# Two state-space layers: layer 1's first projections moved into layer 0's end, softplus in halves within the scans, B rows by transposes

**Profiler page.** One profiled execution on the slowest core, in us unless ns is written; L12 is line 12 of the kernel. 1 busy time (PEld: TensorE's weight loads), 2 busy tenths in 40 slices (PEclk: granted clock), 3 DMA queues, 4 the chain that ended last, 5 costly groups with the idle time before them and its releaser, 6 DMA issues. The chain is left out here.

```text
span 829.7 us, 8837 instructions
## 1 busy us (share of the span) xinstructions
PE 674.1 (81%) x2947; PEld 396.1 (48%) x2947; DVE 595.0 (72%) x793; ACT 489.3 (59%) x898; POOL 444.9 (54%) x248
## 2 busy tenths in 40 slices
PE   4836766688699999999887599999999961599993
PEld 2334444432354455545422355454545451488883
DVE  6795665474789989898564789989898859653331
ACT  3552432476987787878367988777768542122321
POOL 1235654001698787777501588777778714035536
PEclk9966788596699999999998599999999965699997
DMA  5000000001023322222001032322223171012213
GB/s 181 0 3 1 1 0 0 1 3 54 28 99 89 88 83 85 88 87 92 26 2 56 25 93 86 89 87 83 86 88 85 43 280 51 2 13 27 24 17 27
DMA packets 30332, 47.14 MB, mean 57 GB/s; under 512 B 3512, under 2 KB 12104, under 8 KB 29776
## 3 DMA queue, kind: packets, MB, share of 16 engines
q1 hardware_dynamic: 25600, 44.45, 17.2%
q0 software_dynamic: 4688, 2.13, 2.9%
HBM read 42.07 MB, written 4.49 MB: 56 GB/s over the span
## 5 line engine op out<-in xcount | busy, mean ns | idle before, releaser
L1067 PE MATMUL ps<-hc_all,ident 128*128 128x512 f32 x512 | 238.2, 602 | 6.5 <-DVE y_sb L1508 2.7
L465 POOL TENSOR_TENSOR hc_all<-hs_all,c_row 128x1024 f32<-128x1024 f32 x88 | 207.2, 2363 | 38.6 <-DVE hs_all L1534 38.5
L1534 DVE TENSOR_TENSOR_SCAN hs_all<-da,ps 128x1024 f32<-128x1024 f32 x88 | 198.6, 2272 | 25.7 <-PE ps L1099 17.5
L758 ACT ACTIVATE da<-big,a_neg 128x511 f32<-128x511 f32 x256 | 169.9, 711 | 72.8 <-DVE w_ffn L1534 58.1
L1067 PEld LDWEIGHTS ps<-hc_all,ident 128*128 128x128 f32 x512 | 91.2, 192 | 96.9 <-issue 79.1
L465 POOL TENSOR_TENSOR hc_all<-w_ffn,c_row 128x1024 f32<-128x1024 f32 x40 | 94.5, 2362 | 51.5 <-DVE w_ffn L1534 47.5
L1534 DVE TENSOR_TENSOR_SCAN w_ffn<-da,ps 128x1024 f32<-128x1024 f32 x40 | 91.4, 2286 | 3.6
L519 POOL DMA_INDIRECT out<-hc_all,hs_all x32 | 49.4, 1544 | 51.8 <-issue 30.9
L453 POOL TENSOR_TENSOR big<-big,tmpA 128x1024 f32<-128x1024 f32 x8 | 18.8, 2353 | 106.1 <-DVE big L1472 106.1
L1099 PEld LDWEIGHTS ps<-ident,dbu 128*128 128x128 f32 x432 | 52.1, 145 | 39.4 <-issue 28.1
L1099 PE MATMUL ps<-ident,dbu 128*128 128x128 f32 x432 | 59.0, 282 | 9.9 <-ACT dbu L732 3.6
(11 more groups left out here) (272 smaller groups left out, 1028.8 us busy)
## 6 DMA issues: line engine op xcount, KB each, us to landing
c_row<-c_rows SPq DMA_DIRECT2D x128, 256.0 KB, 3.1
tmpA<-w_in SPq DMA_DIRECT2D x2, 1024.0 KB, 7.3
tmpB<-w_in SPq DMA_DIRECT2D x2, 1024.0 KB, 9.4
x_tok<-x_in SPq DMA_DIRECT2D x2, 512.0 KB, 5.5
out<-x_tok SPq DMA_DIRECT2D x1, 1024.0 KB, 11.4
xm_rows<-xn SPq DMA_DIRECT2D x1, 1024.0 KB, 5.0
w_mod<-w_mod_in SPq DMA_DIRECT2D x2, 384.0 KB, 6.4
w_ffn<-w_ffn_in SPq DMA_DIRECT2D x1, 560.0 KB, 7.7
```

Of the source, the lines that this page charges most:

```text
L465: nc.gpsimd.tensor_tensor(hc[:, n % 4, :, :], hs3[HS_BUF[n]].rearrange("p (i s) -> p i s", i=IC), c_row[:, n % 4, :].unsqueeze(1).to_broad ...
L758: ins = nc.scalar.activation(da[:, n % 2, i, 1:S], dtT[:, b, i, 1:S], ACT.Exp, scale=a_neg[:, l, i, n:n + 1])
L1067: mm = nc.tensor.matmul(ps[:, YS + i, :], ident[:], hc[:, n % 4, i, :], start=(n == 0), stop=(n == NS - 1))
L1534: v.tensor_tensor_scan(hs3[HS_BUF[n]], decay, pair.rearrange("p i s -> p (i s)"), 0.0, ALU.mult, ALU.add).then_inc(c_scan, 1)
```

**Old kernel.**

| what | value |
|---|---|
| time, median of 3 runs | 827.57 us (826.15 to 831.21) |
| the profiled execution's own time | 831.45 us |
| its span in the profile | 829.7 us |
| TensorE busy | 674.1 us (81%) |
| VectorE busy | 595.0 us (72%) |
| ScalarE busy | 489.3 us (59%) |
| GpSimd busy | 444.9 us (54%) |
| mean granted TensorE clock | 0.888 of full |

**Reference program.**

```python
def _selective_scan(u, dt, A, Bm, Cm, Dvec):
    dA = jnp.exp(dt[..., None] * A)
    dBu = dt[..., None] * Bm[:, :, None, :] * u[..., None]
    def step(h, xs):
        dA_t, dBu_t, C_t = xs
        h = dA_t * h + dBu_t
        y = jnp.einsum('bdn,bn->bd', h, C_t)
        return (h, y)
    ...
    return jnp.swapaxes(ys, 0, 1) + u * Dvec

def _mamba_layer(x, W_in, conv_w, conv_b, W_x, W_dt, b_dt, A_log, Dvec, W_out):
    xz = jnp.einsum('bld,ed->ble', x, W_in)
    u, z = jnp.split(xz, 2, axis=-1)
    u = _silu(_causal_conv1d(u, conv_w, conv_b))
    x_dbl = jnp.einsum('bld,rd->blr', u, W_x)
    dt, Bm, Cm = jnp.split(x_dbl, [DT_RANK, DT_RANK + D_STATE], axis=-1)
    dt = jax.nn.softplus(jnp.einsum('blr,dr->bld', dt, W_dt) + b_dt)
    y = _selective_scan(u, dt, -jnp.exp(A_log), Bm, Cm, Dvec)
    y = y * _silu(z)
    return jnp.einsum('bld,od->blo', y, W_out)
```

**Modification.** Three things are changed. (1) At the seam, layer 1's input projections of batch 0 and the u half of batch 1 stand on TensorE among layer 0's last three sums, in other PSUM banks; the first convolution stands ahead of layer 0's last gate, and layer 0's last output projection and its copy stand inside layer 1's front. (2) Softplus: batch 0 is done whole ahead of the scans, with its product dt*u on VectorE; batches 1 to 3 are done among the scans, the logarithm and the addition one channel tile at a time, through bank 6. The dt projection of the last batch moves behind the first row of B. (3) A row of B spread over the partitions comes from four transposes of a broadcast column instead of one matrix product. The two turns of a batch move one state later.

```diff
+        U_BANK, Z_BANK = [[0, 0, 0, 0], [2, 2, 0, 0]], [[2, 2, 2, 2], [4, 0, 2, 2]]
-        LNB = [2, 2, 0, 0]
-        DTU_AT = {1: 2, 4: 3}
+        LN_FIRST = 2
+        EXP_AT = {(0, 0): 1, (0, 5): 2, (0, 15): 3}
+        LN_AT = {(0, 1): (1, 0), (0, 4): (1, 1), (0, 7): (2, 0), (0, 14): (2, 1), (1, 0): (3, 0), (1, 14): (3, 1)}
+        DTU_AT = {(0, 6): 1, (1, 1): 2, (2, 1): 3}
-        AHEAD, OUT_AT, Y_AT, SKIP_AT, TURN_AT = 2, 5, 2, 8, [9, 11]
+        AHEAD, OUT_AT, Y_AT, SKIP_AT, TURN_AT = 2, 5, 2, 8, [10, 12]
...
# GpSimd
-                dt_times_u(0)
-                dt_times_u(1)
...
-                        if b == 0 and n in DTU_AT:
-                            dt_times_u(DTU_AT[n])
+                        if (b, n) in DTU_AT:
+                            dt_times_u(DTU_AT[b, n])
...
# ScalarE
+                def softplus_ln(b, i):
+                    act.wait_ge(q["m_ln"], 3 * b + 1)
+                    after(act, q["m_dt"], 2 * b + i - 1)
+                    if b > 1 and i:
+                        act.wait_ge(c_turned, IC * (l * B + b))
+                    nc.scalar.activation(ps[:, OUT, :], splus[:, b, i, :], ACT.Ln, bias=1.0).then_inc(q["m_ln"], 1)
...
-                    act.wait_ge(c_sum, NS * B)
+                    act.wait_ge(c_sum, NS * B - 2)
...
-                        softplus_ln(0)
-                        softplus_exp(1)
+                        act.wait_ge(q["m_ln"], 1)
+                        nc.scalar.activation(ps[:, LN_FIRST:LN_FIRST + IC, :], splus[:, 0, :, :], ACT.Ln, bias=1.0).then_inc(q["m_ln"], 2)
...
-                        act.wait_ge(pad_ready, l + 1)
+                        act.wait_ge(pad_ready, l + 1 + (l and b > 0))
...
-                    if b == B + 1:
-                        softplus_ln(1)
...
+                    if l and b == 1:
+                        act.wait_ge(c_out, B)
+                        nc.scalar.copy(h1T[:, (B - 1) * S:B * S], ps[:, OUT, :]).then_inc(c_h, 1)
...
+                            magnitude(B - 1)
...
-                        if b == 0 and n < 2:
-                            softplus_exp(2 + n)
-                            softplus_ln(2 + n)
+                        if (b, n) in EXP_AT:
+                            softplus_exp(EXP_AT[b, n])
+                        if (b, n) in LN_AT:
+                            softplus_ln(*LN_AT[b, n])
...
# TensorE
+            def project_in(l, b, half):
...
+                bank = [U_BANK, Z_BANK][half][l][b]
+                if l and b < 3:
+                    if b == 0:
+                        pe.wait_ge(c_scan, NS * B - 1 + half)
+                    elif (b, half) == (1, 1):
+                        pe.wait_ge(c_y, B)
+                    elif (b, half) == (2, 0):
+                        pe.wait_ge(q["m_z"], 2)
+                    else:
+                        pe.wait_ge(q["m_u0"], 2 * b)
...
+                    if b < B and (l, b) != (1, 0):
+                        project_in(l, b, 1)
+                    if (l, b) == (1, 1):
+                        pe.wait_ge(c_h, B - 1)
+                        project_out(0, B - 1)
+                    if b + 1 < B and (l, b) != (1, 0):
+                        project_in(l, b + 1, 0)
...
-                    nc.tensor.matmul(ps[:, BB, :], ident[:, own:own + 1].to_broadcast([P, P]), bc_all[:], start=True,
-                                     stop=True).then_inc(c_bb, 1)
+                    for t in range(TB):
+                        mm = nc.tensor.transpose(ps[:, BB, t * P:(t + 1) * P], b_cols[:, t, own:own + 1].to_broadcast([P, P]), ident[:])
+                    mm.then_inc(c_bb, 1)
...
                 pe.wait_ge(q["m_abs"], B - 1)
+                pe.wait_ge(b_ready, l + 1)
                 row(0, 0)
+                project_dt(B - 1)
                 turn(0, 0)
                 turn(0, 1)
...
                     add_state(NS * (l * B + B - 1) + n, n)
+                    if l == 0:
+                        project_in(1, *[(0, 0), (0, 1), (1, 0)][n - NS + LAG])
...
# VectorE
+                def softplus(b, i):
+                    dve.wait_ge(q["m_ln"], 3 * b + 2 + i)
+                    v.tensor_tensor(dtT[:, b, i, :], dtT[:, b, i, :], ps[:, OUT, :], ALU.add).then_inc(q["m_dt"], 1)
...
-                    dve.wait_ge(c_scan, B * NS)
-                v.memset(u_pad[:, :, :, 0:KC - 1], 0.0).then_inc(pad_ready, 1)
+                    dve.wait_ge(c_sum, B * NS - 2)
+                    v.memset(u_pad[:, 0, :, 0:KC - 1], 0.0).then_inc(pad_ready, 1)
...
+                    if l and b == 0:
+                        dve.wait_ge(c_sum, NS * B)
+                        v.tensor_tensor(y_sb[:], ps[:, YS:YS + IC, :], zT[:, B - 1, :, :], ALU.mult).then_inc(c_y, 1)
+                        v.memset(u_pad[:, 1, :, 0:KC - 1], 0.0).then_inc(pad_ready, 1)
...
+                v.tensor_tensor(dtT[:, 0, :, :], dtT[:, 0, :, :], ps[:, LN_FIRST:LN_FIRST + IC, :], ALU.add).then_inc(q["m_dt"], 1)
...
+                v.tensor_tensor(dtuT[:, 0, :, :], dtT[:, 0, :, :], uT[:, 0, :, :], ALU.mult).then_inc(q["m_dtu"], 1)
...
-                        if b == 0 and n < 2:
-                            softplus(2 + n)
-                if l == 0:
-                    gate_y(B)
+                        if b == 0 and n == 0:
+                            positive(B - 1)
+                        if (b, n) in LN_AT:
+                            softplus(*LN_AT[b, n])
```

More of the change, by code:

```diff
@@ L451, in dt_times_u @@
                 def dt_times_u(b):
-                    pool.wait_ge(q["m_dt"], b + 1)
+                    pool.wait_ge(q["m_dt"], 2 * b + 1)
                     nc.gpsimd.tensor_tensor(dtuT[:, b, :, :], dtT[:, b, :, :], uT[:, b, :, :], ALU.mult).then_inc(q["m_dtu"], 1)
-                dt_times_u(0)
-                dt_times_u(1)
                 for b in range(B):
@@ L660, in _, with magnitude @@
                 q = sems[l]
+                def magnitude(b):
+                    for i in range(IC):
+                        act.wait_ge(q["m_pos"], IC * b + i + 1)
+                        ins = nc.scalar.activation(splus[:, b, i, :], ps[:, DTP[b] + i, :], ACT.Abs,
+                                                   bias=vec(V_BDT + l * IC + i))
+                    ins.then_inc(q["m_abs"], 1)
                 def softplus_exp(b):
@@ L682, in _ @@
                     if b == B + 1:
-                        softplus_ln(0)
-                        softplus_exp(1)
+                        act.wait_ge(q["m_ln"], 1)
+                        nc.scalar.activation(ps[:, LN_FIRST:LN_FIRST + IC, :], splus[:, 0, :, :], ACT.Ln, bias=1.0).then_inc(q["m_ln"], 2)
                     if b < B:
                         act.wait_ge(q["m_in"], 2 * b + 1)
-                        act.wait_ge(pad_ready, l + 1)
+                        act.wait_ge(pad_ready, l + 1 + (l and b > 0))
                         after(act, q["m_conv"], IC * (b - 1))
-                        nc.scalar.copy(u_pad[:, b % 2, :, KC - 1:SP], ps[:, 0:2, :]).then_inc(q["m_u0"], 1)
+                        u_bank, z_bank = U_BANK[l][b], Z_BANK[l][b]
+                        nc.scalar.copy(u_pad[:, b % 2, :, KC - 1:SP], ps[:, u_bank:u_bank + IC, :]).then_inc(q["m_u0"], 1)
                         after(act, q["m_u"], IC * (b - 1))
                         for i in range(IC):
-                            ins = nc.scalar.activation(conv[:, b % 2, i, :], ps[:, i, :], ACT.Identity,
+                            ins = nc.scalar.activation(conv[:, b % 2, i, :], ps[:, u_bank + i, :], ACT.Identity,
                                                        scale=vec(V_CW + (l * IC + i) * KC + KC - 1))
@@ L706, in _ @@
                                                  bias=vec(V_CB + l * IC + i)).then_inc(q["m_u"], 1)
[L707 to L713, removed]
+                    if 2 <= b <= B:
+                        magnitude(b - 2)
                     if b < B:
                         act.wait_ge(q["m_in"], 2 * b + 2)
-                        nc.scalar.activation(zT[:, b, :, :], ps[:, 2:4, :], ACT.Silu).then_inc(q["m_z"], 1)
+                        nc.scalar.activation(zT[:, b, :, :], ps[:, z_bank:z_bank + IC, :], ACT.Silu).then_inc(q["m_z"], 1)
+                    if l and b == 1:
+                        act.wait_ge(c_out, B)
+                        nc.scalar.copy(h1T[:, (B - 1) * S:B * S], ps[:, OUT, :]).then_inc(c_h, 1)
                     if b == B:
@@ L754, in _ @@
                         if n == 0:
-                            act.wait_ge(q["m_dt"], b + 1)
+                            act.wait_ge(q["m_dt"], 2 * b + 1)
                         after(act, c_scan, at - 1)
@@ L772, in _ @@
                             store_h(b)
-                        if b == 0 and n < 2:
-                            softplus_exp(2 + n)
-                            softplus_ln(2 + n)
+                        if (b, n) in EXP_AT:
+                            softplus_exp(EXP_AT[b, n])
+                        if (b, n) in LN_AT:
```

(99 more changed lines are left out.)

**Effect.** Run time went down by 2.4%.

The changed kernel takes 808.77 us at the median (807.10 to 809.59, 4 runs), the kernel before 826.93 us beside it. The ratio is 0.9763, 95% interval 0.9728 to 0.9799: 18.2 us faster by the medians. The profiled execution took 809.59 us with a span of 807.8 us; its granted TensorE clock is 0.883 of full.

What follows compares the result with a forecast made beforehand. VectorE was taken as nearly full in the scan loop, with idle time at the seam. Gains of 6 (seam), 3 (layer starts) and 5 us (loop) sum to 14 us, so 814 us, range 805 to 824.

Steps and rivals of the forecast that it cites:

- The time, 814 us in 805 to 824, and the direction: Whole kernel: likeliest 814 us, range 805 to 824; chance of faster by over 1% 0.68, slower by over 1% 0.08.
- the seam's term: Between the layers: layer 1's first convolution fills VectorE's idle time ahead of layer 0's last gate; 6 of 10.7 us kept.
- The loop term: In the scan loop: four transposes halve a B row's 1.02 us on TensorE; 5 of 17.5 us of scan waits counted.
- The layer's start: Start of each layer's scans: first scan some 5 us earlier, part handed back; 1.5 us a layer kept, 3 in all.
- The path given for what is handed back: Layer's start: last dt projection precedes the second scan's turn; five of six softplus halves and one product return to VectorE later.
- The way to the other side: Among the scans: VectorE waits 2 us for a logarithm at six half additions in two layers, 24 us against 14; 838 us.

**Why the forecast held, and which of its terms were mis-sized.**

The main cause of the measured gain is the row of B: four transposes hold TensorE for 0.43 us where the matrix product held it for 0.86, and at 28 of the 126 steps from one scan to the next that time stood in the scans' way: with the shorter row each of them became 0.2 to 0.5 us shorter. With the rows by transposes alone put into the kernel before, it ran 10.0 us faster (818.91 against 828.9 us); with the old product put back into the changed kernel, all else kept, it ran 14.1 us slower (822.83 against 808.77 us). The whole change brought 18.2 us (808.77 against 826.93 us).

- **The time, 814 us in 805 to 824, and the direction.** 808.77 us lies in the range. The gain was forecast as 13.6 us and measured as 18.2; of the three terms one was too large and two too small. That the sum lies as near as it does is partly luck: the seam's term, nearly twice too large, made up for some of what the other two lacked.
- **The loop term: 5 us from shorter rows. This is the step that was mis-sized, at half its size or less.** The mechanism, a row in half the time on TensorE, was right; its 1.02 us a row is the profile's modelled length, and from a row's start to the next group's it is 0.86, halved to 0.43. The error was to take only the 17.5 us of waits booked straight ahead of a scan to TensorE as the reserve, and to count 5 of them because VectorE was nearly full. Those waits did fall by 5.9 us with short rows alone. But the same shorter queue also let the sums end sooner that VectorE's gate waits for (that wait fell from 10.6 to 7.7 us) and took 1.9 us from waits that the profile books as "issue", where it shows nothing that the engine waited for. In all, the scans became 11.3 us shorter.
- **The seam: 6 us from layer 1's first convolution in VectorE's idle time at layer 0's end.** Too large. Putting the old seam back into the changed kernel cost 3.0 us by the medians; in the traces the stretch from layer 0's last scan to layer 1's first is 3.5 us longer with it (53.57 against 50.09). The idle time did fill as said: the first convolution came 8.8 us sooner. That the second would wait for the pad, the copies and the output projection was seen too, and it came 5.6 us sooner. What was not seen is the end of the front's chain: the projection to B, C and dt of batch 0 stands on TensorE behind a u projection that waits for a bank, and there only 3.5 us were left.
- **The layer's start: with most of softplus moved in among the scans, the first scan some 5 us sooner, 1.5 us a layer kept.** From ScalarE's table load to the first scan it was 13.9 us and became 8.4, so 5.5 us sooner, as said. Kept was more: with short rows and later turns in both kernels, the softplus part of the change brought 5.3 us over two layers (817.07 to 811.80 us), so 2.6 a layer. The path given for what is handed back was wrong in part. It was said that the last dt projection stands ahead of the turn (the transposes that lay a batch's dt*u out by token) that the second scan needs. With the turn put first, the second scan came only 0.6 to 0.8 us closer to the first, and its wait still ended on ScalarE's decay. In that trace the projection reaches the second scan by way of ScalarE, where softplus's magnitude and exponential of the last batch stand ahead of the decay; what another order on ScalarE would bring stays open.
- **The way to the other side: 2 us of waiting at each half addition of softplus for ScalarE's logarithm, 838 us.** It didn't come. Scans that have a half addition between them are 0.6 us further apart, its own length (2.20 to 2.78 us). The twelve half additions (L1501) took 661 ns each, and VectorE stood idle ahead of none of them, as the groups of VectorE in the changed kernel's scans show (busy us, mean ns, idle before):

```profile
L1501 DVE TENSOR_TENSOR big<-big,ps 128x512 f32<-128x512 f32 x12 | 7.9, 661 | 0.0
```

  What ScalarE did hold up is each layer's second scan: of the scans' 23.3 us of idle time 11.6 lie ahead of these two and end on the decay. The price of the moved softplus was real but small: 3.0 us more of scanning in both layers together (379.94 against 376.96 us), the seam as before in both kernels.

That a row by matrix product is dear fits the Trainium skill's "FP8 and Floating Point Precision", section "TensorE Precision Notes": true FP32 takes four passes through the array. The trace agrees in amount: a row by the product is two instructions of 512 columns in 0.86 us with the granted clock at 1.00 (2.4 GHz), so 0.43 us and about two cycles a column for each, four together. The Trainium skill's "TensorE: Matmul & The Clock Gate", section "Terms", calls trn2's transpose mode "4× faster for FP32". Here the transposes are two times faster than the product, 0.43 against 0.86 us for 512 columns, and the measurement decides.

**What to carry to other kernels.**

Where an engine is busy nearly without a break in a stretch, price a shorter instruction by the steps that wait behind it, here 28 steps at 0.2 to 0.5 us. Count every wait that its queue feeds, also those booked as "issue", and not only the one beside the largest group. Where a row is at hand as a column too, spreading it over the partitions in float32 was cheaper by transposes of the broadcast column than by a matrix product, here 0.43 against 0.86 us. A lead won at the head of a chain lasts only to the next place where an engine's order or a bank's reuse sets the pace: at the seam 8.8 us became 3.5.

**What the runs showed of the hardware that was not expected.**

The four TensorE instructions of the last batch's dt projection, at the same place, ran at two speeds. In the profile of the kernel before, the busy times and granted clock (PEclk) of two stretches of layer 1, and the projection to B, C and dt just ahead, were:

```profile
449.20:453.00 3.80, 3.80 (x5) 1.25 (x6) 1.22 (x1) 2.52 (x3) 1.00 (x1) 0.50 0.10 30
443.90:449.20 5.30, 2.00 (x6) 0.39 (x5) 1.41 (x2) 4.33 (x7) 0.00 (x0) 0.98 0.00 0
...
443.99 1.91 PE L1055 MATMUL ps<-tmpA,w_x 128*40 128x512 f32 x4
```

and in the kernel before with the short rows alone, whose front of layer 1 has the same instructions up to the end of these four:

```profile
440.90:443.10 2.20, 2.13 (x5) 0.67 (x5) 0.63 (x1) 2.15 (x4) 0.00 (x0) 0.89 0.07 15
435.00:440.90 5.90, 4.36 (x6) 0.59 (x4) 1.41 (x2) 4.95 (x7) 0.00 (x0) 0.71 0.03 6
...
435.75 3.60 PE L1055 MATMUL ps<-tmpA,w_x 128*40 128x512 f32 x4
```

In the first two lines of each the first figure is the stretch's length, the next ones TensorE's busy time and count (neighbours at the edges counted in), and PEclk stands third from the end. Granted 0.50 of full (1.2 GHz), after 2.00 us of work in 5.30 at 0.98, the four took the whole 3.8 us. At 0.89 of full, after 4.36 us of work in 5.90 at 0.71, they were done in 2.2. The longer work ahead of them is no other work: the projection to B, C and dt took 3.60 us there and 1.91 in the kernel before, so the slow stretch fell on it instead. From ScalarE's table load to layer 1's first scan the two differ by 1.6 us (13.92 and 12.35 us), but from layer 0's last scan to that first scan by only 0.2 (57.72 and 57.51): what is won behind the table load was lost ahead of it.

With the turns one state later as well, an edit inside the scans that leaves this front as it was, the whole stretch is 55.80 us, 1.7 less than with the short rows alone. So a part of a front's time depends on where the clock happens to stand, and a difference of 1 to 2 us between two profiles of a front is not by itself to be read as a cause. That bears on the seam's 3.5 us too; there the mean granted clock was alike in the two kernels, 0.92 from the last scan to the table load and 0.73 from there to the first scan. The runs of one kernel spread by more, 815.04 to 821.38 us for the short rows alone; how much of it is the clock was not tried. The Trainium skill's "TensorE: Matmul & The Clock Gate", section "What's actually happening", says of the slow matmuls at the start of a burst that their number is "run-variable"; the two profiles agree in that the slow clock met other instructions in each.
